# Contexts loaded in thirds over two queues, transposes in four banks copied by two engines, and a new order of layer norm, bias parts and selectors

## The chip, the cores and the metric

One Trainium2 chip, all 8 cores; each core runs the same program on 2 of the 16 batches, and the cores exchange nothing. The metric is the device time of one execution, in microseconds (us), of the slowest core. PE is TensorE, DVE VectorE, ACT ScalarE, POOL GpSimd, SP SyncE.

## The reference, cut to what matters

Two layers of cross-attention. The first has one head, a router over 3 experts and a gate; the second has 16 heads of 8. `context` is (16, 1500, 128), x is (16, 56, 128).

```python
# layer 0: x (56 x 128), context (1500 x 128), cond (128), for each batch
nx = layer_norm(x) * gamma + beta
w = softmax(nx @ Wq @ (context @ Wk).T * 128 ** -0.5)
evidence = w @ (context @ Wv)
combined = concat(nx, evidence, cond)
p = softmax(combined @ router_W + router_b)
h = silu(combined @ e_w1[e] + e_b1[e])                  # 3 experts, 256 wide
g = sigmoid(silu(combined @ gate_w1 + gate_b1) @ gate_w2 + gate_b2)
x1 = x + g * (sum_e p_e * (h @ e_w2[e] + e_b2[e]) @ out_w + out_b)
# layer 1
xq = (1 + scale_q(cond)) * norm(x1) + bias_q(cond)
xkv = (1 + scale_kv(cond)) * norm(context) + bias_kv(cond)
q, k, v = xq @ Wq1 + bq, split(xkv @ Wkv + bkv)
out = x1 + attention16(q, k, v) @ Wp + bp
```

## The kernel before, in words

Each core works on B = 2 batches. A context of 1500 rows lies in SBUF as `ctxn[b]`, 125 partitions x KT = 12 tiles x 128, and is worked on in NC = 3 thirds c of TPC = 4 tiles (500 rows). Each engine has its own list of instructions, written by hand; what joins them are semaphores.

**Loads** (L249 to L267). SP issues all of them on one queue: A (x, identity, small columns), B (Wq, Wk), the two contexts, each as partitions 0 to 111 (672 KB) and 112 to 124 (78 KB) on one semaphore, and then R, D (own and evidence weights), F (anchor weights), C, E, G.

**First layer, up to the router.** PE (from L417): keep-warm products on a zero tile (L414), the centring product, Wqk = Wq Wk^T, the variance (L393, L394), the transpose of the split biases (L429), the transposes of the context to `ctxT` (L407, four to a third, into one of two PSUM banks that take turns in the order of TURNS), the spread of 1/std (L399), q0 (L437), `first_scores(c)` for both batches (L444), the own products of experts and gate (L459), `anchors` (condition and bias products, L464 and L465), `p_transposes` (L478), `evidence` (L485), shift and scale of layer 1 (L501), the transpose of e0 (L505), evT (L509), router logits (L513 to L517), the evidence products (L519), spread of the router weights (L525), experts (L568) and the output product (L572). ACT copies Wqk, the biases and all six transposed thirds from PSUM (L738). DVE (from L951) splits the biases into three bf16 parts (L960 to L964), computes 1/std by `inverse_sqrt(0)` (L905 to L912), nxT, then the statistics of context 0 (`context_stats`, L923, twelve instructions; `context_scales`, L929 to L936, five; `step(b, k)`, L944 to L948, a Newton step of three, each with two inputs in SBUF, NEWTON = 3 of them), the maxima of the first scores (L988), the copies of P0's transposes (L998), sums, e0 (L1007), eT, the scaled weights `wraw` (L1022), the router softmax (lmx L1027, lrec, lw L1032), `hs` (L1037), `hw` (L1044), kc/vc/qc (L1051 to L1053), dl (L1068) and x1T (L1070). The statistics of context 1 lie between those.

**POOL** (from L318): clears, then `identb` and six selector copies `sel` (L326, L328: SBUF to SBUF, bf16 from f32), then waits for `rstd0_steps` and computes `norm(0, c)` (hn, L334, three instructions), clears the pads of v1 (L355, L356), and waits for `rstd1_steps` and `ev_full` for `norm(1, c)` (L334, tile P0T). Later it makes the third parts of the keys (L341).

**Second layer.** keys, values and q from hT; keys are split in three bf16 parts, stored to DRAM by SP (L272) and fetched again in another layout (L280), then maxima, scores, exponentials and values run over 48 units to the end. Nothing of this is edited. PE's list has `keys(0, 1)` behind x1_ready, and everything after it in that order.

Of the kernel before, what the change touches and what calls it, by code (L numbers as in the profile page):

```python
# [23 lines left out]
Q = B * T  # L24
# [76 lines left out]
TURNS = (["Wqk", "bT"] + [f"cT{b}_{c}" for b in range(B) for c in range(NC)]  # L101
# [3 lines left out]
APART = {"k0_0": 6, "k0_2": 5, "kvc": 7, "v0_0": 2, "v0_1": 3}  # L105
# [32 lines left out]
def program(nc, a, out):  # L138
    with ExitStack() as ctx:
# [105 lines left out]

        block = ctx.enter_context(nc.Block())
# [3 lines left out]
        def _(sp):  # L250
# [3 lines left out]
            def load_context(b):  # L254
                source = a["ctx"][b].rearrange("(p t) d -> p t d", t=KT)
                for lo, hi in ((0, CTX_SPLIT), (CTX_SPLIT, KP)):
                    load(f"ctx{b}", ctxn[b][lo:hi, :, :], source[lo:hi])
# [58 lines left out]
        def _(pool):  # L316
# [9 lines left out]
            g.tensor_scalar(identb[:, :], ident[0:W2, 0:W2], 1.0, None, ALU.mult).then_inc(sem("identb_ready"), 1)  # L326
            for slot, part in enumerate(Q_PART):
                g.tensor_scalar(sel[:, part, :, slot:SLOTS:SLOT_STEP], ident.rearrange("p (w r) -> p w r", w=NW),  # L328
                                1.0, None, ALU.mult).then_inc(sem("sel_ready"), 1)
# [20 lines left out]
            pool.wait_ge(sem("loaded_ctx0"), 32)  # L350
# [6 lines left out]
            pool.wait_ge(sem("loaded_ctx1"), 32)  # L357
# [22 lines left out]
        def _(pe):  # L380
# [20 lines left out]
            def transposes(name, b, c, source):  # L401
                u = f"{name}{b}_{c}"
                wait_free(u)
                if name == "hT":
                    pe.wait_ge(sem(f"hn{b}_ready"), c + 1)
                for j in range(TPC):
                    last = tr(turn_bank(u)[:, j * KP:(j + 1) * KP], source[:, TPC * c + j, :], ident[0:KP, 0:KP])  # L407
# [12 lines left out]
            keep_warm(1)  # L420
            pe.wait_ge(sem("loaded_B"), 16)
            fill("Wqk", mm(turn_bank("Wqk")[:, 0:H], pb[:, B_AT["WqT"]], pb[:, B_AT["WkT"]], start=True, stop=True))

            keep_warm(1)
            layer_norm_var(0)
            keep_warm(6)

            pe.wait_ge(sem("bias_parts_ready"), 1)
            fill("bT", tr(turn_bank("bT")[0:3 * NF, 0:128], bias_parts[:, :, :].rearrange("p k f -> p (k f)"), ident))  # L429
            keep_warm(4)  # L430
            pe.wait_ge(sem("loaded_ctx0"), 32)
# [457 lines left out]
        def _(dve):  # L889
# [332 lines left out]
```

## Time and profile before

| | us |
|---|---|
| median of 3 runs (lowest, highest) | 115.94 (115.58, 116.45) |
| the profiled execution, its own time | 114.11 |
| its span on core 5, the slowest | 112.2 |
| spans of the 8 cores | 109.5 to 112.2 |
| busy in the span: PE, DVE, ACT, POOL | 98.3, 71.5, 56.9, 26.2 |

The span runs from the first to the last instruction; the 1.9 us around it are start and end of the execution. The mean granted TensorE clock was 0.937 to 0.973 of full speed over the cores, at full speed up to 58 us. Where no core is named, rows are of core 5.

### The profile page before, as it was taken

Reading aid. Unit: us, or ns where it says so; the run is one execution under the profiler, and the core shown is the slowest. Engines: PE = TensorE matmul, PEld = TensorE weight load, DVE = VectorE, ACT = ScalarE, POOL = GpSimd, SP = SyncE. Lnnn points to the kernel's source line nnn. Section 1 sums busy time; section 2 is a strip of 40 time slices with the busy share of each in tenths; the row PEclk is TensorE's granted clock in tenths of the full one; section 3 lists DMA queues with packets and bytes.
Section 4 is the critical chain, followed back from the end, with each engine's and each line's share of the span. In section 5 each row is a group of like instructions: output and inputs, shape, how many; then the busy total and the mean of one; then the engine's idle time right before and its main releaser. Section 6 shows DMA issues by size and latency. Waiting matters only on the chain.

```text
span 112.2 us, 2643 instructions; the slowest of 8 cores (109.5 to 112.2 us)
## 1 busy us (share of the span) xinstructions
PE 98.3 (88%) x1029; PEld 67.6 (60%) x1029; DVE 71.5 (64%) x203; ACT 56.9 (51%) x122; POOL 26.2 (23%) x37
## 2 busy tenths in 40 slices
PE   5968789999999997899479999769999999989931
PEld 2535536797898676736138476446657566768631
DVE  0797978563684479638955588933899889504040
ACT  4303643420144787796615087514655776797600
POOL 8880001990004534016835000200000000000000
PEclk9999999999999999999965599976999999999985
DMA  3999995000000024558799839995000000000000
GB/s 94 220 244 202 332 408 194 19 0 0 0 0 6 0 90 169 133 176 128 211 242 285 198 42 214 243 229 124 0 6 0 0 6 0 15 1 6 0 0 10
DMA packets 5439, 11.91 MB, mean 106 GB/s; under 512 B 1157, under 2 KB 2949, under 8 KB 5428
## 3 DMA queue, kind: packets, MB, share of 16 engines
q1 hardware_dynamic: 5428, 11.75, 40.3%
q8 instruction: 8, 0.13, 0.5%
q14 instruction: 3, 0.02, 0.1%
HBM read 9.29 MB, written 2.36 MB: 104 GB/s over the span
## 4 chain that ended last, share of the span: by engine, by line
PE 49%; DMA 27%; DVE 9%; SPq 6%; ACT 3%; issue 2%; POOL 1%; DVEq 0%; ACTq 0%; POOLq 0%
DMA k_scr<-kpc 10%; PE bank L677 9%; DMA ctxn<-ctx 9%; DMA kst<-k_scr 8%; PE bank L655 7%; PE bank L620 6%; DVE mx L1110 3%; SPq L280 3%; PE bank L444 3%; PE bank L485 2%; PE bank L407 2%; PE bank L697 2%; PE bank L464 2%; SPq L252 2%; PE bank L546 2%
## 5 line engine op out<-in xcount | busy, mean ns | idle before, releaser
L1110 DVE TENSOR_REDUCE mx<-bank 112x1 f32<-112x500 f32 x48 | 30.3, 673 | 11.9 <-PE bank L620 11.8
L620 PE MATMUL bank<-kst,qblk 96*128 96x500 bf16 x48 | 18.3, 413 | 4.4 <-DMA kst<-k_scr 4.0
L655 PEld LDWEIGHTS bank<-qblk,kst 98*128 98x128 bf16 x192 | 13.8, 102 | 7.1 <-issue 1.8
L655 PE MATMUL bank<-qblk,kst 98*128 98x112 bf16 x192 | 17.7, 220 | 0.3 <-ACT P0T L874 0.2
L874 ACT ACTIVATE pd<-bank 125x448 f32<-125x448 f32 x20 | 10.5, 543 | 12.5 <-PE bank L655 12.4
L414 PE MATMUL bank<-warm 128*128 128x512 bf16 x33 | 11.4, 470 | 1.2 <-DVE warm L951 1.2
L620 PEld LDWEIGHTS bank<-kst,qblk 96*128 96x128 bf16 x48 | 4.7, 104 | 9.9 <-issue 4.2
L874 ACT ACTIVATE P0T<-bank 125x448 f32<-125x448 f32 x15 | 7.8, 542 | 3.0 <-PE bank L655 2.8
L1128 DVE RECIPROCAL rsB<-bank 128x112 f32<-128x112 f32 x4 | 3.4, 853 | 8.1 <-PE bank L688 8.1
L677 PE MATMUL bank<-pd,v 125*32 125x112 f32 x160 | 8.3, 277 | 0.0
L341 POOL TENSOR_TENSOR kpc<-ctxT,kpc 128x500 bf16<-128x500 f32 x5 | 5.7, 1132 | 7.2 <-ACT kpc L796 7.1
L414 PEld LDWEIGHTS bank<-warm 128*128 128x128 bf16 x33 | 3.7, 120 | 5.4 <-issue 2.8
L874 ACT ACTIVATE pe<-bank 125x448 f32<-125x448 f32 x9 | 4.9, 543 | 1.9 <-PE bank L655 1.9
L677 PE MATMUL bank<-P0T,v 125*32 125x112 f32 x120 | 5.7, 267 | 0.1
L334 POOL TENSOR_TENSOR hn<-ctxn,rstd 125x512 f32<-125x512 f32 x3 | 3.0, 1039 | 11.4 <-DVE rstd L948 11.4
L677 PEld LDWEIGHTS bank<-pd,v 125*32 125x32 f32 x160 | 4.9, 114 | 1.1 <-issue 0.3
L334 POOL TENSOR_TENSOR P0T<-ctxn,rstd 125x512 f32<-125x512 f32 x3 | 3.0, 1040 | 9.9 <-DVE rstd L948 9.9
L738 ACT ACTIVATE ctxT<-bank 128x500 f32<-128x500 f32 x6 | 3.4, 587 | 3.6 <-PE bank L407 3.6
L348 POOL TENSOR_TENSOR ctxT<-ctxT,kpc 128x500 f32<-128x500 f32 x3 | 3.4, 1132 | 6.8 <-ACT ctxT L851 6.8
L923 DVE BATCH_NORM_STATS2 st<-ctxn 125x6 f32<-125x128 f32 x24 | 4.9, 277 | 0.0
L791 ACT ACTIVATE kpc<-bank,kc 128x500 bf16<-128x500 f32 x6 | 4.1, 677 | 1.4 <-PE bank L546 1.4
L554 PE MATMUL bank<-wsc,P 128*125 128x128 f32 x24 | 4.3, 333 | 0.2 <-ACT v L824 0.2
(201 smaller groups left out, 189.0 us busy)
## 6 DMA issues: line engine op xcount, KB each, us to landing
kst<-k_scr SPq DMA_DIRECT2D x18, 187.5 KB, 4.9
k_scr<-kpc SPq DMA_DIRECT2D x6, 250.0 KB, 3.4
ctxn<-ctx SPq DMA_DIRECT2D x2, 672.0 KB
kst<-k_scr SPq DMA_DIRECT2D x11, 93.8 KB, 3.0
pd<-D SPq DMA_DIRECT2D x1, 963.0 KB, 10.5
k_scr<-kpc SPq DMA_DIRECT2D x6, 125.0 KB, 5.0
pe<-E SPq DMA_DIRECT2D x1, 512.0 KB, 12.5
pf<-F SPq DMA_DIRECT2D x1, 449.5 KB, 11.2
```

The costliest lines, as they stand in the source:

```text
L334: g.tensor_tensor(hn[b][:, tiles, :], ctxn[b][:, tiles, :], rstd[b][:, tiles].unsqueeze(2).broadcast_to((KP, TPC, H)), ALU.mult).then_inc( ...
L341: g.tensor_tensor(kpc[b][:, 2, at], kr[b][:, at], kpc[b][:, 1, at], ALU.subtract).then_inc(sem(f"kpart{b}_2"), 1)
L348: g.tensor_tensor(kr[b][:, at], kr[b][:, at], kpc[b][:, 0, at], ALU.subtract).then_inc(sem("k1_rest"), 1)
L414: mm(bank[n][:, 0:512], warm[:, 0:128], warm[:, :], start=True, stop=True)
L554: last = mm(turn_bank(u)[0:KP, j * H:(j + 1) * H], hT[b][:, t * KP:(t + 1) * KP], wsc[:, b, H:2 * H], start=True, stop=True)
L620: mm(bank[maxima_bank(n)][:, 0:CH], qblk[0:SLOTS, b, w, :], kst[b][0:SLOTS, w, c * CH:(c + 1) * CH], start=True, stop=True).then_inc(sem(" ...
L655: last = mm(scB[n % 2][:, j * W2:(j + 1) * W2], kst[b][0:ROWS, w, t * KP:t * KP + FULL], qblk[0:ROWS, b, w, 0:W2], start=True, stop=True)
L677: last = mm(accO[g % 2][at:at + VW, 0:W2], v1[b][:, t, w, :], prob[n % NPROB][:, j * W2:(j + 1) * W2], start=(t == 0), stop=(t == KT - 1), ...
L791: run(kpc[b][:, 0, at], turn_bank(u)[:, 0:CH], ACT.Identity, bias=kc[:, b:b + 1]).then_inc(sem(f"kpart{b}_0"), 1)
L874: run(prob[n % NPROB], scB[n % 2][0:KP, 0:HW * W2], ACT.Exp).then_inc(sem("exp_done"), 1)
L923: chain(v.bn_stats(st[b][:, t, :], ctxn[b][:, t, :]))
L1110: v.tensor_reduce(mx[:, n // NC, n % NC:n % NC + 1], bank[maxima_bank(n)][0:W2, 0:CH], AX.X, ALU.max).then_inc(sem("a_free"), 1)
```

## The change

- **Loads.** Each context comes as three thirds of partitions 0 to 111 (224 KB each, semaphores `loaded_ctx{b}_{c}`) and one remainder (`loaded_last{b}`). SP: A, third 0 of context 0, its remainder, B, thirds 1 and 2, then R, D, ... as before. ACT's queue takes context 1: third 0, remainder, thirds 1 and 2, as ACT's first four instructions.
- **Transposes.** TURNS becomes cT0_0, cT1_0, Wqk, cT0_2, cT1_2, bT, ...; cT0_1 and cT1_1 get banks 5 and 6 of their own. DVE copies cT1_0 and cT1_1, ACT the other four. PE waits for each third by itself and runs `first_scores(0)` ahead of thirds 1 and 2.
- **Order on PE.** Wqk after the first two thirds' transposes; bias transpose after first_scores(2); anchors(2,3) from between the P0 transposes to behind the transpose of e0; keep_warm(2,2) and keep_warm(1,2) there go; the early keep_warm(1), (1), (4) become (2) and, between thirds, (1).
- **Order on DVE.** inverse_sqrt(0) to nxT ahead of the split of the biases. Statistics of context 0 in thirds between the maxima; its scales and steps 0 and 1 after the sums, step 2 after e0. Context 1: tiles 3 to 7 after wraw, 8 to 11 after lmx, scales after lw, all three steps after qc.
- **Order on POOL.** identb and selectors from behind the clears to behind the clearing of v1, between norm(0) and norm(1).

```diff
-TURNS = (["Wqk", "bT"] + [f"cT{b}_{c}" for b in range(B) for c in range(NC)]
+TURNS = (["cT0_0", "cT1_0", "Wqk", "cT0_2", "cT1_2", "bT"]
-APART = {"k0_0": 6, "k0_2": 5, "kvc": 7, "v0_0": 2, "v0_1": 3}
+APART = {"cT0_1": 5, "cT1_1": 6, "k0_0": 6, "k0_2": 5, "kvc": 7, "v0_0": 2, "v0_1": 3}
...
+        def context(b):
+            return a["ctx"][b].rearrange("(p t) d -> p t d", t=KT)
+        def load_context(queue, b, c):
+            tiles = slice(TPC * c, TPC * c + TPC)
+            queue.dma_start(ctxn[b][0:CTX_SPLIT, tiles, :], context(b)[0:CTX_SPLIT, tiles]).then_inc(sem(f"loaded_ctx{b}_{c}"), 16)
+        def load_last(queue, b):
+            queue.dma_start(ctxn[b][CTX_SPLIT:KP, :, :], context(b)[CTX_SPLIT:KP]).then_inc(sem(f"loaded_last{b}"), 16)
...
             load("A", pa[:, :], a["A"])
+            load_context(sp, 0, 0)
+            load_last(sp, 0)
             load("B", pb[:, :], a["B"])
-            load_context(0)
-            load_context(1)
+            load_context(sp, 0, 1)
+            load_context(sp, 0, 2)
...
POOL
             pool.wait_ge(sem("loaded_A"), 16)
-            g.tensor_scalar(identb[:, :], ...)
-            for slot, part in enumerate(Q_PART): g.tensor_scalar(sel[...], ...)
-            pool.wait_ge(sem("loaded_ctx0"), 32)
+            context_loaded(0)
             pool.wait_ge(sem("rstd0_steps"), NEWTON)
             for c in range(NC): norm(0, c)
             for b in range(B): (clear v1[b])
+            g.tensor_scalar(identb[:, :], ...)
+            for slot, part in enumerate(Q_PART): g.tensor_scalar(sel[...], ...)
-            pool.wait_ge(sem("loaded_ctx1"), 32)
+            context_loaded(1)
...
PE
             mm(bank[2][:, 0:Q], center, xT, ...)
-            keep_warm(1)
-            (Wqk)
-            keep_warm(1)
+            keep_warm(2)
             layer_norm_var(0)
             keep_warm(6)
-            (bias transpose)
-            keep_warm(4)
-            pe.wait_ge(sem("loaded_ctx0"), 32)
             transposes("cT", 0, 0, ctxn[0])
             layer_norm_spread(0)
-            transposes("cT", 0, 1, ctxn[0])
+            transposes("cT", 1, 0, ctxn[1])
+            (Wqk)
             (q0)
-            transposes("cT", 0, 2, ctxn[0])
-            pe.wait_ge(sem("loaded_ctx1"), 32)
-            transposes("cT", 1, 0, ctxn[1])
-            transposes("cT", 1, 1, ctxn[1])
             pe.wait_ge(sem("q0T_ready"), 1)
             first_scores(0)
+            transposes("cT", 0, 1, ctxn[0])
+            transposes("cT", 1, 1, ctxn[1])
+            keep_warm(1)
+            transposes("cT", 0, 2, ctxn[0])
             transposes("cT", 1, 2, ctxn[1])
             first_scores(1)
             first_scores(2)
+            (bias transpose)
...
             p_transposes(1)
-            anchors(2, 3)
             p_transposes(2)
...
-            keep_warm(2, 2)
             tr(et, e0[:, :], ident)
-            keep_warm(1, 2)
-            anchors(4, 5)
+            anchors(2, 3)
             mm(evt, pd[:, D_AT["Wv"]], eT[:, :], ...)
-            anchors(6)
+            anchors(4, 5, 6)
...
ACT
+            load_context(act, 1, 0)
+            load_last(act, 1)
+            load_context(act, 1, 1)
+            load_context(act, 1, 2)
...
+            copy_transposes("cT", 0, 0, ctxT)
             copy("Wqk", ...)
-            copy("bT", ...)
-            for c in range(NC): copy_transposes("cT", 0, c, ctxT)
             (q0T)
-            for c in range(NC): copy_transposes("cT", 1, c, ctxT)
+            copy_transposes("cT", 0, 1, ctxT)
+            copy_transposes("cT", 0, 2, ctxT)
+            copy_transposes("cT", 1, 2, ctxT)
+            copy("bT", ...)
...
DVE
+            inverse_sqrt(0) ... nxT
+            copy_transposes(1, 0)
             (split of the biases)
-            inverse_sqrt(0) ... nxT
-            context_stats(0, range(KT))
-            context_scales(0)
-            step(0, 0)
             for c in range(NC):
                 (maximum of s0[c])
                 if c == 0:
-                    step(0, 1)
+                    copy_transposes(1, 1)
+                if c < NC - 1: context_stats(0, (third c))
             (nm0)
-            step(0, NEWTON - 1)
+            context_stats(0, (third 2))
             context_stats(1, range(KT // 4))
             (copies of P0T, sum0, rs0)
-            context_stats(1, range(KT // 4, KT))
+            context_scales(0)
+            step(0, 0)
+            step(0, 1)
             (e0)
+            step(0, 2)
             (eT, scq to bik, wraw)
-            context_scales(1)
+            context_stats(1, range(KT // 4, 2 * TPC))
             (lmx)
-            step(1, 0)
+            context_stats(1, range(2 * TPC, KT))
             (lrec, lw)
-            step(1, 1)
+            context_scales(1)
             (hs, hw, kc, vc, qc)
-            step(1, 2)
+            for k in range(NEWTON):
+                step(1, k)
```

## Rows read from the trace of the kernel before

**Rows 1.** The chain that ended last, in order of time: start, us, what.

```profile
3.03 9.85 DMA ctxn<-ctx
...
12.92 0.66 PE bank L407 x4
13.60 0.59 ACT ctxT L738
...
14.33 1.06 PE bank L444 x4
...
15.97 1.83 PE bank L444 x8
17.79 1.75 PE bank L459 x14
...
20.47 1.07 PE bank L478 x8
...
23.09 2.77 PE bank L485 x48
...
26.84 0.45 PE bank L414 x2
...
34.88 1.52 PE bank L568 x12
36.41 0.85 PE bank L546 x2
37.26 0.21 PE bank L572 x2
```

**Rows 2.** Timeline of core 1, PE: start, us, operation, [idle before <-releaser].

```profile
13.41 1.07 PE L407 MATMUL bank<-pa,ctxn 125*128 125x125 f32 x8 [0.73 <-DMA ctxn<-ctx]
```

**Rows 3.** Timeline of core 5, DVE, 3 to 9 us.

```profile
4.08 3.94 DVE L960 CAST bias_b<-pa 128x7 bf16<-128x7 f32 x1
```

**Rows 4.** Timeline of core 5, POOL, whole span.

```profile
3.73 0.56 POOL L326 TENSOR_SCALAR identb<-pa 112x112 bf16<-112x112 f32 x1 [0.49 <-DMA pa<-A]
4.27 3.72 POOL L328 TENSOR_SCALAR sel<-pa 128x128 bf16<-128x128 f32 x6
19.35 3.03 POOL L334 TENSOR_TENSOR hn<-ctxn,rstd 125x512 f32<-125x512 f32 x3 [11.36 <-DVE rstd L948]
...
23.84 1.35 POOL L356 MEMSET v<- 125x1440 f32 x1
35.09 3.03 POOL L334 TENSOR_TENSOR P0T<-ctxn,rstd 125x512 f32<-125x512 f32 x3 [9.90 <-DVE rstd L948]
```

**Rows 5.** DMA issues: tile, queue, operation, count, KB, median us to landing.

```profile
pd<-D SPq DMA_DIRECT2D x1, 963.0 KB, 10.5
...
pa<-A SPq DMA_DIRECT2D x1, 196.5 KB, 2.8
```

**Rows 6.** Timeline of core 5, DVE, 25 to 39 us.

```profile
25.98 0.35 DVE L1007 TENSOR_SCALAR e<-bank,rs 128x128 f32<-128x128 f32 x1 [1.55 <-PE bank L485]
...
28.14 0.61 DVE L1022 TENSOR_SCALAR wraw<-pc,sck 128x256 f32<-128x256 f32 x2
...
30.40 0.16 DVE L1027 TENSOR_REDUCE lmx<-bank 112x1 f32<-112x3 f32 x1 [0.86 <-PE bank L517]
...
34.38 0.16 DVE L944 SCALAR_TENSOR_TENSOR nt<-rstd 125x12 f32<-125x12 f32 x1
...
37.95 0.30 DVE L1070 TENSOR_TENSOR x1T<-dl,pa 128x112 f32<-128x112 f32 x1
```

**Rows 7.** Timeline of core 5, DVE and POOL, 40 to 56 us.

```profile
54.83 1.13 POOL L348 TENSOR_TENSOR ctxT<-ctxT,kpc 128x500 f32<-128x500 f32 x1 [0.27 <-ACT ctxT L851]
54.93 1.05 DVE L1121 TENSOR_TENSOR nm_parts<-nm,nm_parts 112x2 bf16<-112x2 f32 x1
```

**Rows 8.** Timeline of core 4, DVE, 3 to 9 us.

```profile
3.97 0.60 DVE L960 CAST bias_b<-pa 128x7 bf16<-128x7 f32 x1
...
4.69 0.48 DVE L964 TENSOR_TENSOR bias_rest<-pa,bias_b 128x7 f32<-128x7 f32 x1
```

More of the change, by code:

```diff
@@ L348, in rest, with context_loaded @@
                 g.tensor_tensor(kr[b][:, at], kr[b][:, at], kpc[b][:, 0, at], ALU.subtract).then_inc(sem("k1_rest"), 1)
-            pool.wait_ge(sem("loaded_ctx0"), 32)
+            def context_loaded(b):
+                pool.wait_ge(sem(f"loaded_last{b}"), 16)
+                for c in range(NC):
+                    pool.wait_ge(sem(f"loaded_ctx{b}_{c}"), 16)
+            context_loaded(0)
             pool.wait_ge(sem("rstd0_steps"), NEWTON)
@@ L356, in _ @@
                 g.memset(v1[b][:, :, :, 17:VW], 0.0).then_inc(sem("v1_set"), 1)
-            pool.wait_ge(sem("loaded_ctx1"), 32)
+            g.tensor_scalar(identb[:, :], ident[0:W2, 0:W2], 1.0, None, ALU.mult).then_inc(sem("identb_ready"), 1)
+            for slot, part in enumerate(Q_PART):
+                g.tensor_scalar(sel[:, part, :, slot:SLOTS:SLOT_STEP], ident.rearrange("p (w r) -> p w r", w=NW),
+                                1.0, None, ALU.mult).then_inc(sem("sel_ready"), 1)
+            context_loaded(1)
             pool.wait_ge(sem("rstd1_steps"), NEWTON)
@@ L405, in transposes @@
                     pe.wait_ge(sem(f"hn{b}_ready"), c + 1)
+                else:
+                    pe.wait_ge(sem(f"loaded_last{b}"), 16)
+                    pe.wait_ge(sem(f"loaded_ctx{b}_{c}"), 16)
                 for j in range(TPC):
@@ L748, in _ @@
             run(xcg[:, :], bank[2][:, 0:Q], ACT.Copy, scale=small["gamma"]).then_inc(sem("xcg_ready"), 1)
+            copy_transposes("cT", 0, 0, ctxT)
             copy("Wqk", Wqk[:, :], turn_bank("Wqk")[:, 0:H], scale=float(H) ** -0.5)
-            copy("bT", biasT[:, :], turn_bank("bT")[0:3 * NF, 0:128])
-            for c in range(NC):
-                copy_transposes("cT", 0, c, ctxT)
             act.wait_ge(sem("q0T_clear"), 1)
@@ L755, in _ @@
             run(q0T[:, :, 0:T], bank[2][:, 0:Q].rearrange("p (b t) -> p b t", b=B), ACT.Copy).then_inc(sem("q0T_ready"), 1)
-            for c in range(NC):
-                copy_transposes("cT", 1, c, ctxT)
+            copy_transposes("cT", 0, 1, ctxT)
+            copy_transposes("cT", 0, 2, ctxT)
+            copy_transposes("cT", 1, 2, ctxT)
+            copy("bT", biasT[:, :], turn_bank("bT")[0:3 * NF, 0:128])
             act.wait_ge(sem("max0_ready"), 1)
@@ L956, in _, with copy_transposes @@
             v.tensor_copy(condQ[:, :].rearrange("p (b t) -> p b t", b=B), condT.unsqueeze(2).broadcast_to((128, B, T))).then_inc(sem("condQ_ready"), 1)
+            inverse_sqrt(0)
+            v.tensor_reduce(heads[:, :], ident[:, 0:SLOTS].rearrange("p (h r) -> p h r", h=2), AX.X, ALU.add).then_inc(sem("heads_ready"), 1)
+            dve.wait_ge(sem("condTh_ready"), 1)
+            v.scalar_tensor_tensor(out=condS[:, :], in0=condTh[:, :], scalar=1.0, in1=condH[:, :], op0=ALU.add,
+                                   op1=ALU.mult).then_inc(sem("condS_ready"), 1)
+            dve.wait_ge(sem("xcg_ready"), 1)
+            dve.wait_ge(sem("rB_ready"), 1)
+            chain(v.tensor_tensor(xr[:, :], bank[4][:, 0:Q], xcg[:, :], ALU.mult))
+            chained()
+            v.tensor_scalar(nxT[:, :], xr[:, :], small["beta"], None, ALU.add).then_inc(sem("nx_ready"), 1)
+            def copy_transposes(b, c):
+                u = f"cT{b}_{c}"
+                dve.wait_ge(*full(u))
+                v.tensor_copy(ctxT[b][:, c * CH:(c + 1) * CH], turn_bank(u)[:, 0:CH]).then_inc(turn_free[turn(u)[0]], 1)
+            copy_transposes(1, 0)
             left = pa[:, A_AT["hidden_b"]]
```

41 lines of the change are left out of this document (17 added, 24 removed).

## The prediction

> **What bounds the kernel now.** I read the chain of waits first, in order of time [rows 1]. Until 12.88 us it hangs on the loads: the last of context 1 lands there. From then to 38 us it is nearly all PE: transposes, first scores (L444), the own products (L459), anchors, transposes of P0, evidence (L485), and so on to the output product L572 at 37.26. On core 1 it lands half a microsecond later still [rows 2]. PE cannot start the evidence side earlier, because first_scores needs both contexts and the own products stand behind it in PE's list. The layer norm is late too, but under the loads: on core 5 DVE holds one 7-column cast for 3.94 us [rows 3], beside the six selector copies on POOL [rows 4], and ya comes that much later. That costs nothing today: on core 4, where the cast took 0.60 [rows 8], the first scores still wait for context 1. Behind 38 us everything (key parts, stores, fetches, maxima, the PE-bound second half) follows from x1T, which is ready at 38.25 (37.95 + 0.30, [rows 6]). So I forecast the change of x1T's end and carry it to the end of the span one for one.
>
> **Loads.** Three thirds and a small remainder replace one 672 KB copy and its remainder, and context 1 moves to ACT's queue. The bytes in front of the last third of context 0 (0_2) are the same as in front of the end of context 1 now, so I put its landing at the same 12.9. The bounds: 11.9, if the second queue keeps the DMA engines fuller, 13.9, if pieces of a third of the row cost something or A and B, now beside context 1, push the rest back. D is needed at 16.1 in the new order and lands now at 4.79 + 10.5 = 15.3 [rows 5]: 0.8 us of cover. Four issues on ACT cost it about what they cost SP (0.35 to 0.49 each in the chain, under 2 us), while A is awaited anyway: nothing. A may land half a microsecond later beside context 1's first third; the norm has over 3 us of room under the loads: nothing.
> The Trainium skill ("DMA: Bandwidth & Descriptors", Issuing engines are not separate DMA queues) says that issuing from two engines saves issue time alone. By that rule the 11.9 falls away; 12.9 and 13.9 stay.
>
> **From the last third to the transposes of P0.** Now: 12.92 to 20.47. Then: only cT0_2 and cT1_2 are left, 1.07 for eight transposes, to 14.0; scores 1 take 1.06 (the x4 at 14.33), scores 2 0.92 (half of 1.83), and ACT's second copy is done at 14.75, before scores 2: 16.0. Bias transpose 0.1, own products 1.75, anchors 0 and 1 0.93 (19.54 to 20.47): 18.77. Gain 1.7. DVE's side: the maxima of thirds 1 and 2 take 0.68 each, four statistics of 0.2 between them, so nm is at about 17.5 and the first Exp at 18.4: just under PE's 18.77. The maximum of third 0 and copies cT1_0 and cT1_1 lie in the wait for the last third. The split bias (five small DVE operations) lies there too, now without POOL beside it.
>
> **Evidence to router.** anchors(2,3) leave the gap ahead of p_transposes(2) and fill the wait for e0 in place of three keep-warm products: 0.67 of PE (0.45 [rows 1] and 0.22) go, but the wait for the evidence copy keeps about 0.1. Net gain 0.5: lmx at 30.40 - 2.2 = 28.2 [rows 6]. DVE's new load there, scales 0.9 and two steps of 0.6, ends just when the evidence does (23.3): free. With nothing else, x1T would end at 38.25 - 2.2 = 36.05.
>
> **POOL, the disputed part.** norm(0) now needs step(0,2), behind e0: 0.9 us after its start at 23.36 (0.12 behind the evidence, as 25.98 now), so it starts at 24.4, not 19.35. From the start of hn to the end of the memsets are 5.8 us [rows 4] (23.84 + 1.35 - 19.35), so identb starts at 30.2 and, with two short holds by DVE, up to 30.5. It and the selectors take 4.24 (3.73 to 7.99) and end at 34.4 to 34.7. Before the change they lay where nobody was in a hurry; now three things meet them or are pushed by them.
> - wraw (28.14 now [rows 6], 25.1 then) is a DVE operation beside norm(0)'s three. What blocks DVE: L1121, two inputs in SBUF, started 0.1 after POOL's L348 and ended with it, 1.05 in place of 0.16, and then went ahead of the next POOL operation, on all eight cores [rows 7]. So I let each wraw wait for one norm operation: done at 26.7, with the five statistics 27.8, before lmx at 28.2. Free. Bounds 0 and 1.6 us on lmx (lost to all three).
> - context_scales(1) now follows lw: last four statistics to 29.1, lw to 29.5, scales to 30.3, its last two-input operation to 30.12. identb starts at 30.2 to 30.5. It is just clear; hs, which needs the same DVE, is 0.5 late and that is covered by PE's list up to L568 (34.88 - 2.2, [rows 1]).
> - The three steps(1,k), nine operations with two SBUF inputs, (0.2 apart; the last step begins at 34.38 now, [rows 6]) come due at 32.6, in the selectors. Against these a waiting DVE mostly loses: on core 5 and five others the cast waited for all of them [rows 3]; on core 4 it and the next ones lost only 0.3 to 0.4 each [rows 8]. The slowest of eight cores sets the time, so I take the loss: they start at 34.6 and take 1.83 (nine times 0.2): 36.4. norm(1) starts at 36.5, where it started 2.9 us ahead of x1T before (35.09 against 37.95) and was over in time. Now dl ends at 37.0 and x1T (two SBUF inputs) waits for norm(1)'s first operation, to 37.6.
> The Trainium skill ("SBUF — State Buffer", Who interferes with whom) has the loser blocked until the other operation is done, one operation. The trace differs: 3.94 us is six operations. By the rule alone the steps would lose about 0.4 each at first and x1T would end near 37.0, 0.6 better than my sum; the measurement decides, and the rule's outcome is the mild form of rival 1.
>
> **Sum.** x1T ends at 37.6 against 38.25: -0.65. Against the profiled execution: 114.11 - 0.65 = 113.5. That execution was 1.83 under the median of the runs shown (115.94); on their footing the forecast is 115.3, 0.6% less: no measurable change (about 1% is what can be told from none). Half of what the loads free is given back at POOL. Its own range, with the last third at 11.9 to 13.9, is 114.3 to 116.3.
>
> **Rivals.**
> 1. The steps get through, or the selectors end sooner than I think, and x1T meets little: the full -2.2, 113.7. Its mild form, each of the first five or so operations losing 0.3 to 0.4 as on core 4, ends the steps near 35.8 and x1T near 37.0: 114.7. The two share this rival's chance, two to one for the full form. For it: core 4 [rows 8], and the short waits [rows 7]. Against it: all eight cores must be lucky, and norm(1) cannot start before the selectors end, so it falls on x1T in any case unless dl comes first.
> 2. Slower, by one mechanism: context_scales(1) misses its gap. If its tail (var ends 30.12, rstd 30.3) or anything ahead of it is 0.2 us later, or a wraw loses twice beside norm(0), DVE stands behind identb and all selectors, to 34.7. Then hs 0.5, second hs 0.6, hw 0.9: 36.75; experts 1.52, keys 0.85, output product 0.2: 39.3; x1T behind norm(1) at 40.25, 2.0 later than now: 117.9. It decides from 0.2 us on: for it the narrow gap, and six cores of eight that lost. Against it: if the holds of wraw delay POOL, the gap widens by the same. If wraw loses even to the memsets, 4 us more would follow, 5 chances in 100 within this rival.
> 3. The thirds land late: last third at 14.1 or D behind 16.9. Each microsecond is one in x1T: 116.5. For it: three times as many pieces for the same bytes, and D's 0.8 of cover. Against it: A, 196 KB, lands 2.8 after its issue in the same queue [rows 5].
>
> **How the numbers follow.** Forecast 0.38, rival 1 0.27, rival 2 0.27, rival 3 0.08. Of the forecast's own case a quarter lies under 114.8 (a landing 0.6 sooner), nearly all the rest within 1%. Faster by over 1%: 0.27 + 0.10 = 0.37. Slower: 0.27 of rival 2 and part of rival 3, less the mild outcomes: 0.27. Within 1%: 0.36. The range goes from rival 1 with an earlier landing to rival 2 with a bit more: 112.9 to 118.4.
>
> **What would show it.** In the profile after: the last cT transposes at 12.9 (loads), p_transposes at 18.8, lmx at 28.2, identb at 30.2 to 30.5 and the selectors' end at 34.5, scales before identb, steps(1) stretched to the selectors' end, norm(1) at 36.5, x1T ending at 37.6, and the same 74 us from there to the end. Wrong would be: steps(1) at 0.2 each beside the selectors (rival 1), hs behind 34 us (rival 2), the last transposes behind 14 (rival 3), or a second half of another length.

## The result, and the profile after

The changed kernel takes 122.67 us (median of 4 runs, 120.87 to 123.56) against 116.19 of before beside it (115.58 to 118.02): 1.056 times as long, 95% interval 1.044 to 1.068. The forecast was 115.3 with a range up to 118.4; the time lies outside it, on the slow side. The profiled execution took 120.87 us, with a span of 118.8 on core 5, the slowest. In some executions the cores of one die run longer at a lower granted clock; the ratios and intervals of this text leave those executions out, the medians take in all.

The chain of waits of core 5 after the change, in order of time (start, us, what). It answers to [rows 1]:

```profile
0.73 4.47 DMA pa<-A
5.24 0.77 PE bank L435 x2
...
7.43 2.17 PE bank L430 x6
...
15.71 1.88 PE bank L454 x8
17.80 1.55 PE bank L473 x14
20.29 1.57 PE bank L492 x12
21.85 2.77 PE bank L499 x48
...
30.71 1.01 DVE lw L1062
32.27 3.62 DVE rstd L951
...
38.95 2.83 PE bank L579 x12
```

Three things are to be seen. The first piece is now A, which lands 4.47 us after its issue, not 2.8 [rows 5]; behind it PE of this core never waits for a load again, and still the transposes of P0 (L492) start at 20.29, hardly earlier than the 20.47 of before. In the middle stands one VectorE operation of 3.62 us on a tile of 12 columns. And the expert products (L579), which took some 1.5 us before, take 2.83.

A late A costs more than its own delay. PE's keep-warm products of 512 columns take 0.43 us each at the lower level of its clock and 0.21 at the upper. In the trace before, the upper level is there at 5.2 to 7.3 us on all eight cores. After the change, PE stood idle for 1.0 to 2.2 us ahead of A on six cores, and on those the products still take 0.43 at 8.5 us; that is the 2.17 of the six products above. The other two cores got A after an idle time of 0.4, and the upper level at 4.6 and 6.1 us. One of them, core 7, then waited for the third of the context and for B, which lands at 8.9 to 10.2 us on the eight cores (4.0 to 4.5 before):

```profile
7.71 0.65 PE L423 MATMUL bank<-pa,ctxn 125*128 125x125 f32 x4 [0.72 <-DMA ctxn<-ctx]
...
10.26 0.49 PE L444 MATMUL bank<-pb 128*128 128x128 f32 x2 [1.26 <-DMA pb<-B]
```

Its granted clock fell to half from 11.0 to 17.8 us, and its transposes of P0 came last of all, at 22.55.

The DMA issues of the same core (tile, queue, operation, count, KB, median us from issue to landing), for [rows 5]:

```profile
pd<-D SPq DMA_DIRECT2D x1, 963.0 KB, 10.1
...
ctxn<-ctx ACTq DMA_DIRECT2D x3, 224.0 KB, 6.8
ctxn<-ctx SPq DMA_DIRECT2D x3, 224.0 KB, 8.2
...
pa<-A SPq DMA_DIRECT2D x1, 196.5 KB, 4.5
```

VectorE and GpSimd on core 5 (start, us, engine line operation, out<-in), for [rows 6] and [rows 4]:

```profile
26.51 1.48 DVE L1052 TENSOR_SCALAR wraw<-pc,sck 128x256 f32<-128x256 f32 x2
...
29.67 0.16 DVE L1057 TENSOR_REDUCE lmx<-bank 112x1 f32<-112x3 f32 x1 [0.71 <-PE bank L528]
...
30.71 1.01 DVE L1062 TENSOR_SCALAR lw<-lexp,lrec 112x3 f32<-112x3 f32 x1
...
32.07 0.17 DVE L949 SCALAR_TENSOR_TENSOR var<-nt,dm 125x12 f32<-125x12 f32 x1
32.27 3.62 DVE L951 TENSOR_SCALAR rstd<-var 125x12 int32<-125x12 int32 x1
32.38 3.51 DVE L1067 SCALAR_TENSOR_TENSOR hs<-zt,bank 128x336 f32<-128x336 f32 x2
```

```profile
25.76 3.13 POOL L338 TENSOR_TENSOR hn<-ctxn,rstd 125x512 f32<-125x512 f32 x3 [22.51 <-DVE rstd L963]
...
30.35 1.34 POOL L365 MEMSET v<- 125x1440 f32 x1
31.68 0.50 POOL L366 TENSOR_SCALAR identb<-pa 112x112 bf16<-112x112 f32 x1
32.15 3.71 POOL L368 TENSOR_SCALAR sel<-pa 128x128 bf16<-128x128 f32 x6
39.30 3.03 POOL L338 TENSOR_TENSOR P0T<-ctxn,rstd 125x512 f32<-125x512 f32 x3 [3.44 <-DVE rstd L963]
```

Read by their ends: lw ends at 31.72 with the memset (31.69), the int32 operation L951 at 35.89 with the selectors (35.86). On all eight cores L951 ends 0.02 to 0.03 behind the selectors. The operations with two inputs in SBUF just ahead of it were hardly held: var (L949) takes its usual 0.17 while identb runs. hs, right behind it in VectorE's list, is what the gate product waits for. PE around that hole, with the granted clock, in stretches of core 5 (us, length, PE, PEld, DVE, ACT and POOL busy, PEclk, DMA share, GB/s):

```profile
26.00:29.00 3.00, 3.00 (x20) 2.25 (x20) 2.97 (x12) 0.27 (x1) 3.00 (x5) 1.00 0.00 0
29.00:32.00 3.00, 3.00 (x17) 2.98 (x17) 2.21 (x10) 0.81 (x3) 3.00 (x5) 0.59 0.00 0
32.00:34.00 2.00, 2.00 (x16) 2.00 (x16) 1.93 (x5) 0.54 (x1) 2.00 (x5) 0.77 0.00 0
34.00:36.00 2.00, 0.28 (x3) 0.08 (x2) 1.90 (x3) 0.25 (x1) 1.86 (x4) 1.00 0.00 0
36.00:40.00 4.00, 3.94 (x15) 3.16 (x16) 2.87 (x15) 1.33 (x3) 0.70 (x1) 0.54 0.02 4
40.00:43.00 3.00, 3.00 (x11) 2.28 (x11) 0.00 (x0) 0.27 (x1) 2.33 (x3) 0.50 0.00 0
```

PE is at the lower of its two levels (1.2 GHz, PEclk 0.50) from about 29.5 to 33, and again from 36.4 to 43.2. The first fall comes while PE is never idle: before it stand the five anchors (L478, L479) and the router's products of three columns. The second comes behind the hole. In the trace before, PEclk is 1.00 on all eight cores up to 57 us; after the change, a fall comes on all eight between 26.3 and 31.5 us, and on six of them a second one, or the same one, lasts until 42.8 to 45.1 us.

The bill of core 5, to the end of x1T: 44.35 against 38.25, so +6.1. Up to the transposes of P0, won 0.2 instead of 1.7; from there to lmx, won 0.55, as forecast; lmx to the gate product (36.06), 6.39 instead of 2.82, lost 3.6; from the gate product to x1T, 8.29 instead of 5.03, lost 3.3. The first fall stretched the expert products L530 from 1.79 to 3.29 us, but on this core PE then stood idle for 1.8 ahead of the gate product, so that stretch cost nothing here. From x1T to the end of the span 74.45 against 73.95. So little was lost in the second half. On average over the cores x1T ends 5.5 us later (43.9 against 38.4) and the span is 4.4 longer (115.6 against 111.2).

### The profile page after: what moved, and what is told of

Same layout as the page of the kernel before. It is cut to its first block, busy times and chain, and to the rows that moved or that the text cites. A ratio compares the mean times of both kernels' runs of the same rounds, so it can differ in the third digit from the quotient of the medians.

```text
span 118.8 us, 2649 instructions; the slowest of 8 cores (109.6 to 118.8 us)
## 1 busy us (share of the span) xinstructions
PE 101.6 (85%) x1023; PEld 69.9 (59%) x1023; DVE 72.8 (61%) x205; ACT 55.7 (47%) x120; POOL 26.2 (22%) x37
## 4 chain that ended last, share of the span: by engine, by line
PE 53%; DMA 14%; SPq 13%; DVE 13%; issue 3%; ACT 2%; DVEq 0%; ACTq 0%
SPq L288 11%; PE bank L688 9%; PE bank L666 6%; DMA kst<-k_scr 6%; PE bank L631 5%; DMA k_scr<-kpc 4%; DMA pa<-A 4%; PE bank L423 4%; DVE mx L1141 3%; DVE rstd L951 3%; PE bank L430 3%; PE bank L454 2%; PE bank L579 2%; PE bank L499 2%; PE bank L557 2%
## 5 line engine op out<-in xcount | busy, mean ns | idle before, releaser
L1141 DVE TENSOR_REDUCE mx<-bank 112x1 f32<-112x500 f32 x48 | 30.2, 671 | 13.1 <-PE bank L631 12.9
L666 PE MATMUL bank<-qblk,kst 98*128 98x112 bf16 x192 | 17.8, 221 | 0.3 <-ACT P0T L889 0.2
L666 PEld LDWEIGHTS bank<-qblk,kst 98*128 98x128 bf16 x192 | 13.8, 103 | 7.1 <-issue 1.9
L430 PE MATMUL bank<-warm 128*128 128x512 bf16 x27 | 9.6, 491 | 1.2 <-DVE warm L966 1.2
L688 PE MATMUL bank<-pd,v 125*32 125x112 f32 x160 | 9.1, 291 | 0.0
L688 PE MATMUL bank<-P0T,v 125*32 125x112 f32 x120 | 6.5, 284 | 0.1
L430 PEld LDWEIGHTS bank<-warm 128*128 128x128 bf16 x27 | 3.2, 125 | 5.2 <-issue 3.1
L749 ACT ACTIVATE ctxT<-bank 128x500 f32<-128x500 f32 x4 | 2.2, 586 | 5.7 <-PE bank L423 5.7
L688 PEld LDWEIGHTS bank<-P0T,v 125*32 125x32 f32 x120 | 3.5, 115 | 1.3 <-ACT pe L889 0.4
L688 PE MATMUL bank<-pe,v 125*32 125x112 f32 x72 | 4.2, 279 | 0.0
```

The lines of the kernel that those rows point to most:

```text
L430: mm(bank[n][:, 0:512], warm[:, 0:128], warm[:, :], start=True, stop=True)
L666: last = mm(scB[n % 2][:, j * W2:(j + 1) * W2], kst[b][0:ROWS, w, t * KP:t * KP + FULL], qblk[0:ROWS, b, w, 0:W2], start=True, stop=True)
L688: last = mm(accO[g % 2][at:at + VW, 0:W2], v1[b][:, t, w, :], prob[n % NPROB][:, j * W2:(j + 1) * W2], start=(t == 0), stop=(t == KT - 1), ...
L1141: v.tensor_reduce(mx[:, n // NC, n % NC:n % NC + 1], bank[maxima_bank(n)][0:W2, 0:CH], AX.X, ALU.max).then_inc(sem("a_free"), 1)
```

## The experiments

The comparison kernel of each is the kernel before, run on the same chip beside it; the runs came in three batches on three chips. "Fall" means that the granted clock of a core drops to half between 20 and 48 us.

**Selectors early.** The seven copies stand ahead of the first layer norm, behind a wait for the split bias:

```diff
+            pool.wait_ge(sem("bias_parts_ready"), 1)
+            g.tensor_scalar(identb[:, :], ident[0:W2, 0:W2], 1.0, None, ALU.mult).then_inc(sem("identb_ready"), 1)
+            for slot, part in enumerate(Q_PART):
+                g.tensor_scalar(sel[:, part, :, slot:SLOTS:SLOT_STEP], ident.rearrange("p (w r) -> p w r", w=NW),
+                                1.0, None, ALU.mult).then_inc(sem("sel_ready"), 1)
             context_loaded(0)
```

> The changed kernel with identb and the six selectors moved to the wait for the last thirds, behind the split of the biases (POOL waits for bias_parts_ready), ahead of norm(0). My theory: DVE's rstd operation (3.62 us in the changed kernel) no longer stands behind the selectors, hs is ready about 3.4 us sooner, PE has no 1.8 us hole ahead of the gate product and its clock stays up behind it; x1T ends 5 us sooner than 44.35, the time falls by 4.5 to 5.5 us against the changed kernel, to 1.0 to 1.02 of the kernel before. Rival (the late A and the loads alone made it slow): no more than 0.5 us is won, 1.05. Rival (the clock falls for a reason of its own behind 36 us): half the gain, 1.03.

Measured: 119.85 us (ratio 1.025, interval 1.008 to 1.042). L951 takes 0.17 on all eight cores, and no core has the second fall; the first is there on all eight. x1T ends at 37.5 to 41.7. VectorE on core 3 shows what is left; the memsets still follow the layer norm:

```profile
30.15 1.00 DVE L1063 TENSOR_SCALAR lw<-lexp,lrec 112x3 f32<-112x3 f32 x1
...
31.64 0.17 DVE L952 TENSOR_SCALAR rstd<-var 125x12 int32<-125x12 int32 x1
```

The median is 2.8 us under the changed kernel, where 4.5 to 5.5 were expected. So the place of the selectors carries about 3 us of the loss, and not all of it.

**Selectors early, context 1 behind A.** The same, and ScalarE waits for A before it issues its four loads:

```diff
+            act.wait_ge(sem("loaded_A"), 16)
             load_context(act, 1, 0)
```

> As the run before, and ACT issues the loads of context 1 only when A has landed. My theory: A lands at 3.6 as in the kernel before (5.2 in the changed one), the norm and first_scores(0) come 1.5 us sooner, and the last third still lands by 13, so everything is 1.2 to 1.5 us sooner than in the run with the selectors alone: 0.99 to 1.0 of the kernel before. Rival (the bytes decide, not the order): context 1 lands later by what A gains, no difference to the run before.

Measured: 124.17 us (ratio 1.073, interval 1.060 to 1.086), a miss: slower than without the wait. A has landed by 3.61 on seven cores, at 4.22 on the eighth. But ScalarE, core 0:

```profile
4.59 1.23 ACTq L252 DMA_DIRECT2D ctxn<-ctx  x2
5.86 1.28 ACT L762 ACT_TABLE_LOAD   x1 [5.86 <-issue]
...
7.26 0.24 ACT L764 ACTIVATE sq<-bank 128x112 f32<-128x112 f32 x1
```

Four issues and the table load now lie behind A and ahead of the square of the layer norm, which starts at 7.26 (5.69 on the same core of the changed kernel). PE idles 2.4 us ahead of the variance, the clock falls between 7 and 19 us on five cores, and P0's transposes start at 21.7 to 26.8. I had priced the wait as if it held only loads; it held a queue of work for the norm. So the run says nothing on what an early A is worth.

**Keep-warms back beside e0**, in the changed kernel: `keep_warm(2, 2)` ahead of the wait for e0 and `keep_warm(1, 2)` behind the transposition, as before.

> The changed kernel with the three keep-warm products beside the transpose of e0 put back (0.67 us of PE). If their removal is what lets the granted clock fall to half at about 29.5 us on core 5, the clock is at full between 29 and 33 us and L530 takes 1.8 us in place of 3.3; the time still falls by less than 1 us, as hs waits for DVE until 36 us anyway. If not, the clock falls as before and the time is the changed kernel's or up to 0.5 us more.

Measured: 125.79 us (122.17 to 127.24; a ratio wasn't formed): 3.1 us over the changed kernel, and outside both of the expected outcomes. The fall is there on all eight cores, at 30.0 to 35.7 us. On cores 0, 1 and 6 lw itself now met the selectors (it ends at 35.39, 36.55 and 36.09, with them). The removed keep-warms alone are not what cost the clock, in this state of the rest.

**Keep-warms in the hole**, in the changed kernel: `keep_warm(8, 1)` ahead of the wait for hs.

> The changed kernel with 8 keep-warm products (1.7 us at full clock) in PE's hole ahead of the gate product. If the hole is what lets the clock fall behind 36 us, the experts' products take 1.6 us in place of 2.9 and x1T ends 3.3 us after the same stall less late: 3 us or so are won, 1.03 of the kernel before. If not, the clock stays low there and the time is the changed kernel's.

Measured: 121.25 us (ratio 1.050, interval 1.037 to 1.063), 1.4 us under the changed kernel, where 3 or so were expected. On all eight cores the first fall is there, and no separate second one; on cores 1, 2, 5 and 6 the time from the gate product to x1T is 5.5 us instead of 8.1 to 8.3. On the other four the first fall lasts to 35 us or longer, and the gate product comes 1.3 to 2.9 us behind hs. Filling a hole cures its consequence and leaves the hole.

**One queue.** All eight context loads on SyncE, in the changed kernel, those of both contexts alternating, B behind the first third of both:

```diff
             load_context(sp, 0, 0)
             load_last(sp, 0)
+            load_context(sp, 1, 0)
+            load_last(sp, 1)
             load("B", pb[:, :], a["B"])
...
-            load_context(act, 1, 0)
-            load_last(act, 1)
```

> Only the queue of the second context's four loads changes against the kernel after: SyncE issues them, between those of the first, and ScalarE issues none. Theory (the second queue's transfers, under way from 0.72 us, are what delays A): A is there at 3.7 us on all eight cores, as before the change, the first context transposes start by 8.5 us instead of 9.4, and the P0 transposes near 19 instead of 20.2; the selectors still hold the scales, so the time falls by about 1 us only, 121 to 122 us. Rival (A is late because thirds of 512-byte and longer rows share the engines with it, whichever queue they come from): A at 4.5 to 5.5 us again and 122.7. Third: the loads are then late themselves, a wait of TensorE on the context appears in the trace before 16 us and the P0 transposes stay at 20.2 or later.

Measured: 121.28 us (ratio 1.053, interval 1.039 to 1.067). PE on core 5, whose first product on A now follows its keep-warm products without a wait:

```profile
3.71 0.67 PE L438 MATMUL bank<-pa 128*128 128x112 f32 x2
...
7.54 0.59 PE L426 MATMUL bank<-pa,ctxn 125*128 125x125 f32 x4
```

A has landed by 3.61 on seven cores, at 4.01 on the eighth (4.2 to 6.1 with two queues), and the transposes of P0 start at 17.2 to 18.3: 2.1 to 3.4 us ahead of before, more than I had forecast for the whole edit of the loads. The theory of the second queue holds. Against the changed kernel, 1.2 us were expected there, and the transposes come 2.7 earlier on average (0.5 to 4.9 over the cores). The difference fits what was said above: the keep-warm products reach 0.21 us at 4.1 to 6.9 us on all eight cores, B lands at 7.6 to 8.3, and no core has a fall ahead of 20 us. The time hardly moved, since the selectors held the scales to the same point (L951 ends with them on all eight cores) and the clock fell at 24 to 28 us on seven cores, at 32 on the eighth.

**Anchors back**, on top of selectors early: anchors 2 and 3 between the P0 transposes, keep-warms beside e0, anchors 4 and 5, then 6.

> The kernel with the selectors early (119.85 us), and in it TensorE's order around the evidence as before the change: anchors 2 and 3 between the P0 transposes, three keep-warms beside the transposition of e0, anchors 4 and 5, then 6. In all traces with the five anchors in one stretch ahead of the router the granted clock falls to half at 26 to 32 us on all eight cores, in the trace before on none. Theory (that order is what lets the clock fall): the clock stays at 1.00 until 40 us on at least six cores, the expert products behind the evidence take 1.8 us and not 3.3, and x1T ends 2 us earlier against the P0 transposes, so that the time is 117 to 118 us. Rival (the clock falls because of what the other engines do, or by something that the early idle time of TensorE leaves behind): the fall is at 28 to 32 us again on all cores, 120 us or more.

Measured: 120.06 us (ratio 1.037, interval 1.018 to 1.055): half a miss. From 20 us on the clock is at 1.00 until 35 us on seven of eight cores, where the same kernel with the change's order had the fall on all eight, so the order on PE is what let it fall. But the time didn't come: on cores 4, 5 and 7 it falls at 35 to 37 us instead, behind a wait of PE. On cores 4 and 7, lw ends 1.9 us after lmx's start (1.01 before), hs follows it, PE waits. On core 5, the second wraw took 3.92 us (0.35 before), through a norm operation and all four memsets; lmx came 13.5 us behind the start of P0's transposes, against 10.7 on the other cores:

```profile
28.35 4.88 DVE L1056 TENSOR_SCALAR wraw<-pc,sck 128x256 f32<-128x256 f32 x2
...
34.12 0.14 DVE L1061 TENSOR_REDUCE lmx<-bank 112x1 f32<-112x3 f32 x1
```

That is the loss to the memsets, 4 us, that the prediction gave 5 chances in 100 within rival 2; here it came on one core, and that core has the latest x1T of its trace. On core 6 the clock was low from 11.1 to 17.9 us, behind a wait of 1.68 for B. A was still late (4.1 to 5.4), and x1T ended at 38.7 to 45.1.

**All four**: selectors early, anchors back, one queue, and the memsets of v1 ahead of the first layer norm, behind the selectors.

> Selectors early, anchors and keep-warms as before the change, all loads on SyncE's queue, and the memsets of v1 moved ahead of the first layer norm's products (behind the selectors). If the four causes found so far are all there are (A late, clock, scales behind the selectors, VectorE's small operations behind the memsets), x1T ends at 36.5 to 37.5 us, a microsecond or two under the 38.25 of before, and the time is 114 to 115 us. If what is left of the change costs by itself (norm 0 later, five later stages), x1T ends at 38 or later and the time is 116 or above.

Measured: 116.10 us (114.19 to 117.85, 10 runs; before 116.74 in 13 runs; ratio 0.989, interval 0.976 to 1.001): no measurable difference from before, and 6.6 us under the change. x1T ends at 36.6 to 38.8, on average at 37.27 against 38.44, with one fall among eight cores. The time lies above the 114 to 115 us of the first expected outcome, and x1T, on average, where it said. So the four causes account for the loss. The spans' mean is 111.05 against 111.2, though: 1.0 of the 1.2 us won at x1T on average is given back by the end.

**Leave one out.** The four edits interact through the clock, so each was taken out of the last kernel alone. (The kernel before took 116.92 beside them, 114.73 to 119.68.)

> The kernel with all four edits (median 116.1 us, x1T ending at 36.6 to 38.8) and the copies of ident and of the selectors put back to where the change has them, behind the first layer norm's products: at about 27.6 to 31.9 us there. Theory (the copies hold VectorE's operations on the scratchpad until all seven are done): lw and the scales stand in that stretch, hs is released only at about 32 us instead of 30.5 to 31, TensorE has a hole of 1 us or more ahead of the gate product, the granted clock falls behind it on some of the cores; x1T ends at 38 to 39 where it doesn't and at 41 to 43 where it does, and the time is 118 to 120 us. Rival (with the memsets gone the copies are early enough and cost no more than 0.3 us): 116.1 within 0.5.

> The kernel with all four edits and TensorE's order around the evidence put back to that of the change: no anchors between the P0 transposes, no keep-warms at e0, five anchors ahead of the router. Theory (this order lets the clock fall): granted clock at half between 25 and 31 us on all eight cores, the expert products behind the evidence 3.3 us instead of 1.8; e0 comes 1.05 us earlier after the P0 transposes, so x1T ends at 37 to 38.5, and the time is 116.5 to 118. Rival (the fall needs the selectors or the memsets beside it as well): the clock at 1.00 until 40 us, x1T at 36 and 115 us.

> The kernel with all four edits and the second context's loads put back to ScalarE's queue. Theory (the second queue is what delays A): A at 4.2 to 5.5 us instead of 3.7 to 4.0, the P0 transposes at 19 to 21.5 instead of 17.5 to 18.4, all behind them as in the kernel with the four edits: x1T ends at 38.5 to 41 on the latest core, 117.5 to 119 us. Rival (the two queues only shuffle which load is late, and the slowest core doesn't change): 116.1 within 0.5.

> The kernel with all four edits and the four memsets of v1 put back behind the first layer norm's products. Theory (a memset of 1.3 us holds a VectorE operation that reads and writes the scratchpad until it ends): lw ends 1.9 us after lmx starts instead of 1.24, hs 0.7 us later, TensorE waits 0.5 to 1.5 us there, and on about half of the cores the granted clock falls to half at 34 to 37 us: x1T at 37.5 where it doesn't and at 41 where it does, 117.5 to 119 us. Rival (the clock's fall in the earlier kernel came from its late loads): 116.5 or less, clock at 1.00 until 40 us.

| kernel | us | x1T ends | cores with a fall |
|---|---|---|---|
| all four | 116.10 | 36.6 to 38.8 | 1 |
| all but selectors early | 120.22 | 38.9 to 44.9 | 7 |
| all but PE's order | 119.28 | 35.7 to 42.2 | 7 |
| all but the memsets early | 118.57 | 37.3 to 42.1 | 2 |
| all but one queue | 117.75 | 37.6 to 41.4 | 0 |

Prices by the medians 4.1, 3.2, 2.5 and 1.7 us. Of the four theories' times, those of the memsets and of the queue were met; the selectors cost a little more than their 118 to 120 us, and PE's order more than its 116.5 to 118, with x1T up to 42.2 instead of 38.5. Of the rivals none held, though the memsets brought the fall on two cores only, not on half. No intervals of the ratio were formed for these, and "all four" ran at another time and on another chip (114.19 to 117.85): only the price of the selectors (120.01 to 121.39) lies clear of its spread, the other three overlap it (order 117.12 to 121.28, memsets 117.70 to 119.83, queue 116.98 to 118.62) and rest on the traces as well: the falls, lw at 1.9 us after lmx, A at 4.6 to 5.9 us. In "all but one queue" the slowest core, 6, isn't the one with the latest A (its A is the earliest, 4.55): it waited 1.40 for B, its clock was low from 10.8 to 17.7 us, and x1T ended at 41.4. So the price of the second queue is that of a late A on most cores and of a late B on the slowest. The prices sum to 11.4, more than the 6.6 lost. A likely reason, not tested, is that the edits share what they cost: a late hs moves the path and lets the clock fall, and a clock already low can't fall again.

The selectors' hold at its plainest, core 6 of "all but selectors early", VectorE and GpSimd:

```profile
29.31 2.20 DVE L1064 TENSOR_SCALAR lw<-lexp,lrec 112x3 f32<-112x3 f32 x1
```

```profile
27.23 0.53 POOL L369 TENSOR_SCALAR identb<-pa 112x112 bf16<-112x112 f32 x1
27.73 3.75 POOL L371 TENSOR_SCALAR sel<-pa 128x128 bf16<-128x128 f32 x6
```

lw, three columns wide, waits from 29.31 to 31.51; the selectors end at 31.48. On each of the eight cores lw ends within 0.04 us of them. In the changed kernel it was L951 that lost, here it is lw. (On cores 3 and 4 of the changed kernel lw fell beside identb and got through in 0.23 and 0.33; L951 behind it lost.) The same operation beside no copies ("all four", core 6):

```profile
29.35 0.23 DVE L1065 TENSOR_SCALAR lw<-lexp,lrec 112x3 f32<-112x3 f32 x1
```

and beside a memset that ends at 30.96 ("all but the memsets early", core 6):

```profile
30.07 0.92 DVE L1065 TENSOR_SCALAR lw<-lexp,lrec 112x3 f32<-112x3 f32 x1
```

The Trainium skill ("SBUF — State Buffer", Who interferes with whom) counts a tensor_scalar among the operations that can take the shared pair of ports, and says of a VectorE instruction with two SBUF inputs that it isn't held by a GpSimd instruction that only writes. The traces agree with both: 0.23 becomes 0.92 beside a memset for lw, which has one tensor input, while the layer norm's ya, with two, keeps its 0.16 beside a memset that runs from 5.35 to 6.69 (core 6 of "all but selectors early", VectorE and GpSimd):

```profile
6.19 0.16 DVE L929 SCALAR_TENSOR_TENSOR ya<-ta,ya 112x1 f32<-112x1 f32 x1
```

```profile
5.35 1.34 POOL L364 MEMSET v<- 125x1440 f32 x1
```

Beside copies, which also read SBUF, operations with two inputs lost little in these traces: var took 0.17 to 0.33 us in 29 cases (0.17 alone), dm 0.17 to 0.25 in 36, and none of them waited for the last copy.

The clock with the change's order on PE, core 5 of "all but PE's order", where neither selectors nor memsets are near:

```profile
24.00:26.00 2.00, 2.00 (x13) 1.50 (x13) 2.00 (x7) 0.27 (x1) 2.00 (x3) 1.00 0.00 0
26.00:30.00 4.00, 4.00 (x21) 3.80 (x22) 2.80 (x18) 0.81 (x3) 0.79 (x1) 0.61 0.00 0
30.00:34.00 4.00, 4.00 (x21) 4.00 (x21) 1.94 (x4) 0.80 (x2) 0.00 (x0) 0.50 0.01 4
34.00:40.00 6.00, 6.00 (x23) 4.70 (x23) 2.05 (x13) 1.59 (x4) 3.03 (x3) 0.50 0.00 0
```

PE is counted busy throughout, in the fall too. The one core of this kernel that kept 1.00, core 7, had x1T at 35.71, the earliest of all traces, 17.8 us behind its transposes of P0 against 19.0 on the same core of "all four": the new order is 1 us better where the clock doesn't answer.

**Before, with the selectors late**: the kernel before, the seven copies behind the memsets.

> The kernel before with one edit: the copies of ident and of the selectors stand behind the memsets of v1, so at about 25.2 to 29.4 us. Theory (GpSimd's copies hold those VectorE operations that read only the scratchpad and write it, for as long as the seven follow each other without a gap): the newton steps and scales that stand in that stretch (wraw at 28.14, the scales at 28.5 to 29.5) end only at the copies' end near 29.5 us, lmx moves by about 1 us and the second layer norm's products are not moved: 116.5 to 117.5 us. Rival (the copies are harmless where VectorE has work that doesn't wait, and it was only the place right ahead of the gate product that cost): 116.2, within 0.5 us of before. In both cases the clock stays at 1.00 until 40 us, as the order on TensorE is that of before.

Measured: 116.98 us (ratio 1.012, interval 0.993 to 1.030), within what can be told from no change. The copies ran at 24.7 to 30.7 us; x1T ends at 37.8 to 39.1 on six cores, as before. My "1.00 on all cores" missed: on cores 4 and 5 the clock fell at 30 to 32 us and the gate product came 2.5 to 2.8 us behind hs. In time the run doesn't decide between the two expected outcomes, but its trace does. VectorE and GpSimd on core 0:

```profile
28.04 1.11 DVE L1022 TENSOR_SCALAR wraw<-pc,sck 128x256 f32<-128x256 f32 x2
```

```profile
25.58 4.04 POOL L355 TENSOR_SCALAR sel<-pa 128x128 bf16<-128x128 f32 x6
```

The two wraw, which are also TENSOR_SCALAR from SBUF to SBUF, lose 0.5 us (0.60 before; 1.11 to 1.30 over the cores) and are done at 29.15, ahead of the copies' end at 29.62, and from the transposes of P0 to lmx it takes 10.0 us on all eight cores, as before. So the theory missed, in its form "held until all seven are done", and the rival held: the copies are nearly free there. Why wraw gets in between two copies, and L951 and lw don't, no run shows.

## Why the prediction was wrong, point by point

- **"The norm has over 3 us of room under the loads: nothing"** is the first step that failed. The direction was seen, the size (half a microsecond) was low (PE's first product on A came 0.6 to 2.4 us later), and above all the room belonged to the kernel before. Once the loads stop being the bound, what they covered is the bound: on core 5, from A on, PE's list to P0 is filled without one wait for a load, so A's delay passed on in full, and more, as PE's clock came up later too. The gain of 1.7 became 0.2. With A on time it is 2.1 to 3.4 (one queue). B, which the prediction named only for the landing of the last third, came 5 us later and held core 7.
- **The last third at 12.9, D's cover**: the last piece of context landed at 11.3 to 12.5 us and D at 13.8 to 14.7, both sooner than said, and neither held PE on core 5. So the sum started from a load that no longer bounded anything: it should have started from A. Rival 3 (a late last third) didn't happen; the loads that were late were the first ones.
- **Evidence to router, net 0.5**: right, 0.55 on core 5, as long as the clock is 1.00.
- **wraw loses one norm operation each**: the sum held, 1.48 for two against 1.6, ahead of lmx. It came as 0.43 for the first, hardly held, and 1.12 for the second.
- **"context_scales(1) is just clear"** failed, by 0.6 us (L951 at 32.27, identb at 31.68). The two sides both came 1.3 to 1.5 later with A, so the gap had stayed; what closed it on core 5 were 0.8 us in which lw and dm stood behind the second memset (on cores 3 and 4 lw was hardly held; there lmx came 1.0 us late, behind the clock's fall). I had counted memsets as harmless for everything but wraw, on no row. Then rival 2 went as it was written, with 3.6 us at L951. It had a chance of 0.27; with the memset in the sum it would probably have been the forecast. Its price (117.9) was mis-sized too, for the next reason.
- **The three steps(1,k) beside the selectors**, held to the copies' end: not tested, as on every core they started behind the copies (37.24 on core 5). The long wait that it was taken from is that of a cast, with one input [rows 3]; the two-input operations that did meet copies here (var, dm) lost 0.2 us at most each.
- **PE's durations were carried over from [rows 1] as if the clock were given.** That is the step behind 3.3 of the 6.1 us on core 5, those between the gate product and x1T; the first fall's 1.5 us in L530 lay there under the wait for hs. The second fall followed the hole that the selectors made: with the hole filled, gate product to x1T took 5.5 us instead of 8.3. I asked of each edit what it did to waits, never what it did to the density of PE's work, though two of the edits (anchors gathered, keep-warms out) changed nothing else.
- **The second half at 74 us**: 74.45 on core 5, right.

The loss as a whole is shown: four edits undo it. Each one left out brings part of it back, the selectors by a time clear of the spread, the other three by times that overlap it and by their traces. Three things stay open. What decides whether a TENSOR_SCALAR is held until the last of several copies or gets in between two. Whether it is the anchors' place or the keep-warms beside them that holds the clock was not separated with the other three causes out of the way: only both together were (the keep-warms alone didn't do it in the changed kernel). And where the 1.2 us won at x1T in "all four" goes: its trace has a wait for a fetch of the key parts that before has not (core 7, 1.31 us up to 62.0) and clock falls at 55 to 63 us, as before has, but no run takes them apart.

## What to carry to other kernels

When an edit removes the bound, re-price everything that you had called free "under" it: cover is a property of the old bound. A long GpSimd sequence without a gap can hold a narrow VectorE operation from SBUF to SBUF until it ends; place it where VectorE reads PSUM or nobody waits for it. A second queue isn't free for the small loads ahead of everything: look when each of them lands. And if an edit re-orders TensorE or thins out what runs beside its small products, put the granted clock into the sum as a term of its own, with its two levels as the ends of the range.

## What the runs showed that I had not expected

- Of two queues started 0.01 us apart, the second delays the first load of the first: A (196 KB) lands at 3.0 to 4.2 us in the seven traces with one queue and at 4.1 to 6.1 in the six with two, apart from the run where ScalarE waited for it, and different from core to core. The Trainium skill ("DMA: Bandwidth & Descriptors", Issuing engines are not separate DMA queues) has all transfers interleave on the same 16 engines; the traces fit that, and here the second queue's loads delayed the one that everything waited for.
- A TENSOR_SCALAR of 112x3 took 0.23 us alone, 0.9 to 1.0 beside a memset and 2.20 to 3.71 beside the selectors; one of 125x12 int32 took 3.62 in place of 0.17; and two of 128x256 got through between the same copies with 0.5 to 0.7 lost.
- The granted clock can fall in a stretch in which PE shows no idle time at all. With the five anchors in a row, a fall between 20 and 48 us is there on 7 or 8 of 8 cores in every trace. With the order of before, such a fall without idle time ahead of it came on none of the eight cores of before, on one each in "anchors back" and "all four", and on two with the selectors late.
- With two queues one core in the changed kernel, and one or two in three of the experiments, had a fall between 7 and 18 us, and five where ScalarE waited for A; in the seven traces with one queue only one core had one (11.3 to 14.7 us, core 5 of "before, with the selectors late").
